# Two attention blocks on one core: a new order of the calls, and the next step's inputs loaded from GpSimd's queue

## The chip, the core and the metric

The kernel runs on one core of a Trainium2 chip. The core has TensorE (PE, matrix products), VectorE (DVE), ScalarE (ACT), GpSimd (POOL) and SyncE (SP, which only issues transfers). Each has its own instruction queue, worked off in order, and they meet by semaphores. The time is the device time of one execution in microseconds; lower is better. The kernel before takes 3697.75 us (median of 3 runs, 3693.33 to 3700.6).

## What is computed

64 samples of 128 rows with 320 channels, and a context of 128 rows with 192 channels for each. Block 0 has 8 heads; the last four context rows are tokens of their own:

```
query, keyt, valt = x @ Wq, enc @ Wk, enc @ Wv        # enc: 124 rows, ca: 4 tokens
hs      = mha(query, keyt, valt)                      # FIRST
ca_hs1  = mha(tokens_as_queries, x, x)                # CA
ca_hs2  = mha(ca_hs1 @ Wq, ca @ Wk_ca, ca @ Wv_ca)    # 4 keys: s4, p4T, hs
x = (hs + ca_hs2) @ Wout + b_out + x
```

Block 1 has 20 heads: `x = attn(ln(x), ln(x)) + x` (SELF), `x = attn(ln(x), context) + x` (CROSS), `x = (a * gelu(g)) @ ff_w2 + ff_b2 + x` with `a, g` the halves of `ln(x) @ ff_w1 + ff_b1`, 1280 channels each. All attention is softmax attention over full rows.

## The kernel before

A pass of the loop handles two samples (G = 2) and the loop runs 33 passes, since the feed-forward part of a pair is done one pass later. A short head before it prepares weights and scales, a tail after it finishes the last pair.

Work on a PSUM bank is a *job*: TensorE fills the bank, and ScalarE and VectorE empty it. The table `BODY` (line 121) gives the order of the jobs of a pass, and the job's number fixes its bank (six banks in turn) and its semaphore values. The names: `ff0` to `ff9` are the 128-channel parts of the first feed-forward product with the gelu on ScalarE; `y0`, `y1` the second product; `Q0T`, `K0T`, `K1T`, `Q1T`, `K2T`, `Q2T` (chunks 0 to 2) the queries and keys of FIRST, SELF and CROSS; `V0`, `V1`, `V2` the values; `S0` to `S27` the raw scores of four heads each, whose row maxima VectorE takes (`maxima`); `mx0` to `mx7` the transposed maxima of a group; `T0` to `T27` the scores again, turned and with the maximum subtracted (`exponents`); `out`, `XT`, `caT` transposed tensors; `vca`, `s4`, `p4T`, `hs` the four-token attention; `mT`, `mB` the extremes of the next step's inputs, for its scales. Units 0 to 3 are CA, 4 to 13 SELF, 14 to 23 CROSS, 24 to 27 FIRST; unit 9 is the first of SELF for the second sample and needs `mx3`.

Each engine's calls are written out by hand in the order of its queue. For a unit n, ScalarE makes two exponentials (`exps`, lines 810 and 811: P in 32 bits, PT in 16 bits), GpSimd subtracts (`low_probabilities`, line 540, called P0 to P27 in the steps), and TensorE multiplies by the values (`attend`). P has two buffers and PT three: `exps(n)` waits for `low_probabilities(n - 2)` and `attend(n - 3)`.

SyncE's `put_low` and `put_split` copy the queries and keys of a chunk from cQ and cK to the stacked forms Q0s, K0s, Qs, Ks, three transfers a chunk (line 406). A SELF chunk first needs GpSimd's `low_split` (line 547). After the last Q1T chunk SyncE loads M4 (`load_products`) and the next pass's inputs (`load_next`, ten transfers on the semaphore `step_loaded`), then goes on to K0T.

VectorE's `extremes_x(i + 1)` (line 1032) waits until all ten transfers of the next step have landed, and it is in VectorE's queue ahead of `low_maxima(i, 3)`:

```
dve.wait_ge(step_loaded, i * LOADS_STEP + LOADS_STEP)
extremes(128, 0, xin[:, :, :], AX.XY)
```

GpSimd's `token_queries` (line 566) ends with a 3.60 us instruction that makes `ca_heads`, which `S0` of the next pass waits for. `deviation` makes 1/sqrt of a variance for the norm of VectorE.

Of the kernel before, what the change touches and what calls it, by code (L numbers as in the profile page):

```python
# [114 lines left out]
def jobs_of(text):  # L115
# [6 lines left out]
    ff0 Q0T0 Q0T1 XT0_0 Q0T2 XT0_1 ff1 K1T0 K1T1 S0 S1 K1T2 Q1T0 S2 S3 mx0 Q1T1 Q1T2 V0_0 mx1 T0 T1  # L122
    ff2 ff3 S4 S5 T2 vca S6 S7 V1_0 T3 S8 S9 mx2 S10 K0T0 T4 S11 T5 S12 S13 T6 V1_1 mx3 T7 caT0 caT1
    T8 mT T9 T10 T11 T12 T13 mB ff4 outT1_0 ff5 ff6 ff7 outT1_1 K0T1 outM1_0 outM1_1 ff8 s4 XT1_0
    XT1_1 ff9 Q2T0 Q2T1 Q2T2 K0T2 S14 S15 y1 S16 S17 S18 V0_1 K2T0 mx4 S19 S20 S21 T14 S22 S23 K2T1
    S24 T15 S25 mx5 T16 S26 T17 T18 T19 T20 p4T T21 mx6 S27 T22 T23 y0 mx7 T24 T25 K2T2 outT2_0 V2_0
    outT2_1 T26 T27 outM2_0 hs0 outM2_1 outT0_0 hs1 V2_1 outM0_0 outT0_1 XT2_0 XT2_1 G outM0_1
# [65 lines left out]
def build(nc, d, out):  # L193
# [4 lines left out]
    with ctx:  # L198
# [182 lines left out]
        def _(sp):  # L381
# [59 lines left out]
            def load_next(i):  # L441
                sp.wait_ge(v_done, v_job(i, LOOP_JOBS, "vca"))
                sp.wait_ge(c16_ready, i + 1)
                sp.wait_ge(xa_ready, i * G + G)
                sp.wait_ge(ca_ready, i + 1)
                sp.wait_ge(vx_ready, i * G + G)
                load_step(i + 1)

            def one_pass(i, stores):
                put_low(i, "Q0T", 0, Q0s, cQ, Q_PARTS)  # L450
# [8 lines left out]
                load_products(i)  # L459
                load_next(i)  # L460
# [4 lines left out]
                put_split(i, "Q2T", 1, Qs, cQ, Q_PARTS)  # L465
                put_split(i, "Q2T", 2, Qs, cQ, Q_PARTS)
                put_low(i, "K0T", 2, K0s, cK, K_PARTS)
                put_next(i, "K2T", 0)
                put_next(i, "K2T", 1)
                put_next(i, "K2T", 2)  # L470
                put_out(i, 0, stores)
                put_out(i, 1, stores)
# [10 lines left out]
            sp.wait_ge(M4_ready, 12)  # L483
            load_step(0)
# [19 lines left out]
        def _(pool):  # L504
# [132 lines left out]
            with nc.Fori(0, STEPS + 1, engines=[pool.engine], hint_back_edge=True) as i:  # L637
                links[0] = 0
                low_split(i, "K1T", 0, cK)
                low_split(i, "K1T", 1, cK)  # L640
                low_context(i)
                low_split(i, "K1T", 2, cK)
                last_bias(i)
# [4 lines left out]
                first_bias(i, 0)  # L648
                first_bias(i, 1)
                zero_bias(i, 0)  # L650
# [7 lines left out]
                low_probabilities(i, 7)  # L658
                low_probabilities(i, 8)
# [7 lines left out]
                x_values(i, 0, OA)  # L667
                low_split(i, "Q2T", 0, cQ)
                low_split(i, "Q2T", 1, cQ)
                low_split(i, "Q2T", 2, cQ)  # L670
                x_values(i, 1, OA)
# [3 lines left out]
                second_bias(i, 0)  # L675
                low_probabilities(i, 17)
                low_probabilities(i, 18)
                second_bias(i, 1)
# [4 lines left out]
                low_probabilities(i, 23)  # L683
                low_probabilities(i, 24)
                low_probabilities(i, 25)
                low_x(i)
                low_probabilities(i, 26)
                low_probabilities(i, 27)
                deviation(i, 2, 0)
# [8 lines left out]
        def _(act):  # L698
# [178 lines left out]
            load_exp_table()  # L877
            assert links[0] == ACT_HEAD_LINKS
            with nc.Fori(0, STEPS + 1, engines=[act.engine], hint_back_edge=True) as i:
# [3 lines left out]
                gelu(i, L, 0)  # L883
                high_chunk(i, "Q0T", 0, cQ, CH0[0], FQ0)
                high_chunk(i, "Q0T", 1, cQ, CH0[1], FQ0)
                high_blocks(i, "XT0_0", hTn, 0)
                high_chunk(i, "Q0T", 2, cQ, CH0[2], FQ0)
                high_blocks(i, "XT0_1", hTn, 1)
                split_context(i)
                gelu(i, L, 1)  # L890
                high_shifted(i, "K1T", 0, cK, 0)
                high_shifted(i, "K1T", 1, cK, 0)
                high_shifted(i, "K1T", 2, cK, 0)
                high_shifted(i, "Q1T", 0, cQ, 3)
                load_exp_table()
                high_maxima(i, 0)
                high_shifted(i, "Q1T", 1, cQ, 3)
                high_shifted(i, "Q1T", 2, cQ, 3)
                first_part(i, "V0", 0, V0, HEADS0, D0, fixed[:, F0:F0 + 1])
                high_maxima(i, 1)  # L900
                exps(i, 0)
                exps(i, 1)
                gelu(i, L, 2)
                gelu(i, L, 3)
                exps(i, 2)
                first_part(i, "V1", 0, V1, HEADS1, D1, V1_FACTOR)
                exps(i, 3)
                high_maxima(i, 2)
                high_chunk(i, "K0T", 0, cK, CH0[0], FK0)
                exps(i, 4)  # L910
                exps(i, 5)
                exps(i, 6)
                first_part(i, "V1", 1, V1, HEADS1, D1, V1_FACTOR)
                high_maxima(i, 3)
                exps(i, 7)
# [3 lines left out]
                exps(i, 11)  # L919
                exps(i, 12)  # L920
                exps(i, 13)
                gelu(i, L, 4)
                high_out(i, 1, 0)
                gelu(i, L, 5)
                gelu(i, L, 6)
                gelu(i, L, 7)
                high_out(i, 1, 1)
                high_chunk(i, "K0T", 1, cK, CH0[1], FK0)
                gelu(i, L, 8)
                next_factors(i, L)  # L930
# [12 lines left out]
                exps(i, 14)
                high_chunk(i, "K2T", 1, cK, CH1[1], FK2)
# [24 lines left out]
                high_blocks(i, "XT2_1", hT3, 1)  # L969
                high_tokens(i, L)  # L970
# [8 lines left out]
        def _(dve):  # L979
# [373 lines left out]
            with nc.Fori(0, STEPS + 1, engines=[dve.engine], hint_back_edge=True) as i:  # L1353
# [686 lines left out]
```

## Time and profile before

| | |
|---|---|
| median of 3 runs | 3697.75 us (3693.33 to 3700.6) |
| the profiled execution | 3700.3 us, its span 3698.4 us |
| instructions | 114778 |
| busy | PE 93%, PEld 75%, ACT 67%, DVE 61%, POOL 56% |
| chain that ended last | PE 44%, issue 20%, POOL 11%, DVE 7%, SPq 6%, ACT 5%, DMA 5% |
| mean granted TensorE clock | 0.956 |

Times are in us from the span's start unless marked ns. PE is matmuls, PEld the loads of their stationary operand, which run beside them. "SPq", "POOLq" are the queues in which transfers are issued. The chain is the work followed back from the last instruction. The idle time of an engine is listed with the work that ended it.

### The profile page before, as it was taken

The numbers are of one execution on the slowest core, as the hardware profiler recorded it, in microseconds if no ns is written. First come the engines' busy times: TensorE is split into PE (matmuls) and PEld (weight loads), VectorE is DVE, ScalarE is ACT, GpSimd is POOL, SyncE is SP. The second block draws the span as 40 slices with busy tenths as digits, with TensorE's granted clock in tenths as the row PEclk, the third lists the DMA queues.
The fourth block names the chain that finished last, engine by engine and source line by source line (L and its number), as shares of the span: only waits on it lengthen the run. The fifth ranks groups of instructions, "written<-read, shape, count | busy, mean of one in ns | idle before, by whom it ended". The sixth has DMA issues, their size and how long they took to land.

```text
span 3698.4 us, 114778 instructions
## 1 busy us (share of the span) xinstructions
PE 3427.4 (93%) x38842; PEld 2788.6 (75%) x38842; DVE 2269.9 (61%) x5540; ACT 2494.6 (67%) x4428; POOL 2070.6 (56%) x2307
## 2 busy tenths in 40 slices
PE   7899999999999999999999999999999999999999
PEld 7677787777777777777777777787777777777777
DVE  6566666566566656666655666665566666556665
ACT  3576676767767676776767677676767767676774
POOL 1565555556655555655555566555556655555664
PEclk6899999999999999999999999999999999999999
DMA  5211111221111122111112211111221111112111
GB/s 185 56 42 44 40 43 48 50 53 46 47 44 42 45 50 52 46 47 42 43 46 50 52 46 47 42 43 46 50 52 46 47 42 43 45 50 52 46 47 26
DMA packets 316267, 183.06 MB, mean 49 GB/s; under 512 B 50107, under 2 KB 315379, under 8 KB 315507
## 3 DMA queue, kind: packets, MB, share of 16 engines
q1 hardware_dynamic: 303936, 173.93, 18.5%
q8 instruction: 367, 6.01, 0.7%
q10 hardware_dynamic: 11955, 3.04, 0.4%
q14 instruction: 9, 0.07, 0.0%
HBM read 70.59 MB, written 24.67 MB: 26 GB/s over the span
## 4 chain that ended last, share of the span: by engine, by line
PE 44%; issue 20%; POOL 11%; DVE 7%; SPq 6%; ACT 5%; DMA 5%; POOLq 1%; ACTq 1%; DVEq 0%
PE bank L1487 41%; SPq L406 5%; DMA Qs<-cQ 5%; DVE mx L1104 4%; PE bank L1514 2%; ACT PT L811 2%; POOL rstd L598 2%; POOL cK L547 1%; POOL cQ L547 1%; ACT L794 1%; POOL c L592 1%; ACT P L810 1%; POOL X L517 1%; POOL rstd L597 1%; PE bank L1609 1%
## 5 line engine op out<-in xcount | busy, mean ns | idle before, releaser
L540 POOL TENSOR_TENSOR PT<-P,PT 128x512 f16<-128x512 f32 (+1 forms) x924 | 1066.9, 1156 | 808.5 <-ACT PT L811 806.2
L1487 PE MATMUL bank<-hT,w_ff_w 128*128 128x256 f16 x5440 | 644.0, 273 | 29.3 <-DVE G L1018 29.3
L1104 DVE TENSOR_REDUCE mx<-bank 128x4 f32<-128x512 f32 (+1 forms) x924 | 588.5, 682 | 115.7 <-PE bank L1487 108.3
L1487 PEld LDWEIGHTS bank<-hT,w_ff_w 128*128 128x128 f16 x5440 | 518.3, 98 | 100.5 <-DVE G L1018 41.0
L1487 PE MATMUL bank<-mxs,pick 84*128 84x128 f16 (+1 forms) x3696 | 513.6, 223 | 0.0
L1183 DVE SCALAR_TENSOR_TENSOR F<-bank,ff_b,gate 128x256 f32<-128x256 f32 x340 | 160.0, 481 | 435.9 <-ACT gate L794 435.9
L1487 PE MATMUL bank<-w_ff,F 128*128 128x320 f32 x1360 | 418.4, 443 | 1.3 <-DVE F L1183 1.3
L1487 PEld LDWEIGHTS bank<-mxs,pick 84*128 84x128 f16 (+1 forms) x3696 | 380.6, 105 | 4.0
L1487 PE MATMUL bank<-Ks,Qs 96*128 96x128 f16 x2640 | 236.0, 235 | 148.3 <-DMA Qs<-cQ 144.3
L1487 PEld LDWEIGHTS bank<-V,PT 128*128 128x128 f16 (+1 forms) x9504 | 336.2, 96 | 48.7 <-issue 23.5
L1487 PE MATMUL bank<-Qs,Ks 96*128 96x128 f16 x2640 | 359.3, 219 | 11.2 <-DVE mxs L1113 7.3
L1487 PE MATMUL bank<-V,PT 128*128 128x17 f16 (+1 forms) x9504 | 352.2, 172 | 0.0
L1487 PEld LDWEIGHTS bank<-Ks,Qs 96*128 96x128 f16 x2640 | 175.4, 105 | 219.3 <-issue 188.1
L794 ACT ACTIVATE gate<-bank,ff_b,scale 128x256 f32<-128x256 f32 x340 | 184.0, 562 | 211.1 <-PE bank L1487 172.7
L810 ACT ACTIVATE P<-bank,log_p,held 128x512 f32<-128x512 f32 x330 | 253.6, 768 | 78.8 <-PE bank L1487 44.4
L597 POOL TENSOR_TENSOR rstd<-mv,eps 128x1 f32<-128x1 f32 x198 | 44.7, 226 | 467.5 <-DVE mv L1171 467.5
L1487 PEld LDWEIGHTS bank<-w_ff,F 128*128 128x128 f32 x1360 | 239.9, 190 | 78.9 <-issue 6.5
L1487 PEld LDWEIGHTS bank<-Qs,Ks 96*128 96x128 f16 x2640 | 252.1, 98 | 30.3 <-DVE mxs L1113 22.7
L810 ACT ACTIVATE P<-bank,log_p,exp_self 128x512 f32<-128x512 f32 x330 | 254.8, 772 | 19.6 <-POOL PT L540 9.8
L811 ACT ACTIVATE PT<-bank,log_p,exp_self 128x512 f16<-128x512 f32 x330 | 253.8, 769 | 0.0
L811 ACT ACTIVATE PT<-bank,log_p,held 128x512 f16<-128x512 f32 x330 | 252.3, 765 | 0.0
L1005 DVE TENSOR_SCALAR whole<-bank,q_factor,qk_b 128x256 f32<-128x256 f32 (+1 forms) x297 | 157.4, 539 | 124.8 <-ACT cQ L723 89.7
(290 smaller groups left out, 7310.6 us busy)
## 6 DMA issues: line engine op xcount, KB each, us to landing
Qs<-cQ SPq DMA_DIRECT2D x402, 64.0 KB, 2.6
Ks<-scratch_k SPq DMA_DIRECT2D x99, 160.0 KB, 4.6
Ks<-cK SPq DMA_DIRECT2D x198, 64.0 KB, 2.6
Q0s<-cQ SPq DMA_DIRECT2D x198, 60.0 KB
K0s<-cK SPq DMA_DIRECT2D x198, 60.0 KB
xin<-in_x SPq DMA_DIRECT2D x34, 320.0 KB, 3.5
out<-X SPq DMA_DIRECT2D x64, 160.0 KB, 1.8
xT<-in_xT SPq DMA_DIRECT2D x68, 128.0 KB, 2.1
```

The source lines that it names most:

```text
L406: sp.dma_start(dst[y * e:(y + 1) * e, at:at + heads, :], src[0:rows[k], part, k, :])\
L540: nc.gpsimd.tensor_tensor(PT[0:keys, n % PT_SLOTS, 1, :], P[0:keys, n % P_SLOTS, :], PT[0:keys, n % PT_SLOTS, 0, :], ALU.subtract).then_in ...
L547: nc.gpsimd.tensor_tensor(dst[0:r, 1, k, :], whole[0:r, m % 3, :], dst[0:r, 0, k, :], ALU.subtract)\
L597: link(i, nc.gpsimd.tensor_tensor(rstd[:, j, b:b + 1], mv[:, j, b, 1:2], eps[:, :], ALU.add))
L598: nc.gpsimd.tensor_tensor(rstd[:, j, b:b + 1], rstd[:, j, b:b + 1], minus_half[:, :], ALU.pow)\
L794: nc.scalar.activation(gate[:, t % 2, :], bank[:, 0:GS], ACT.Gelu, scale=scale[:, 1:2], bias=ff_b[:, FFT + t:FFT + t + 1]).then_inc(a_done, 1)
L810: nc.scalar.activation(P[0:keys, n % P_SLOTS, :], bank[0:keys, :], ACT.Exp, bias=log_p[0:keys, :], scale=by)
L811: nc.scalar.activation(PT[0:keys, n % PT_SLOTS, 0, :], bank[0:keys, :], ACT.Exp, bias=log_p[0:keys, :], scale=by).then_inc(a_done, 1)
L1005: nc.vector.tensor_scalar(whole[0:r, m % 3, :], bank[0:r, 0:GS], q_factor[0:r, :], qk_b[0:r, c + k:c + k + 1], ALU.mult, ALU.add).then_inc ...
L1104: nc.vector.tensor_reduce(mx[:, g % 2, 4 * u:4 * u + 4], bank[:, :].rearrange("p (h s) -> p h s", h=4)[:, :, 0:keys], axis=AX.X, op=ALU.ma ...
L1183: nc.vector.scalar_tensor_tensor(out=F[:, t, :], in0=bank[:, GS:2 * GS], scalar=ff_b[:, t:t + 1], in1=gate[:, t % 2, :], op0=ALU.add, op1= ...
L1487: return nc.tensor.matmul(o, lhsT, rhs, start=start, stop=stop)
```

## The change

- `BODY` has another order, and the calls of TensorE, ScalarE, VectorE and GpSimd follow it. A pass begins with Q0T0, Q0T1, S0, S1 ahead of ff0. ff4, K0T0 and vca stand ahead of S4, where vca stood two jobs behind it and ff4 and K0T0 farther back. K0T1, K0T2, V0_1, s4, K2T0 and K2T1 come earlier; so do the calls of `low_x`. `split_context` is ScalarE's first call of a pass, and the early load of the exponential table moves to the pass's end.
- On GpSimd `token_queries` stands ahead of the last two `deviation` calls, and `last_bias`, `first_bias` and `low_context` ahead of the first `low_split`.
- The ten input loads of the next step are issued by GpSimd between `low_probabilities(i, 7)` and `(i, 8)`, with the waits that SyncE had before them; the first step's ten in GpSimd's head. SyncE loads M4 first in a pass, puts K2T0 between two Q2T chunks, and stores the result before K2T1 and K2T2.
- ScalarE waits for `low_ready` once ahead of the loop.

```diff
 BODY = jobs_of("""
...
+    Q0T0 Q0T1 S0 S1 ff0 Q0T2 XT0_0 XT0_1 ff1 V0_0 mx0 K1T0 K1T1 T0 S2 K1T2 Q1T0 S3 ff2 Q1T1 ff3 ff4
+    Q1T2 K0T0 mx1 T1 vca S4 S5 V1_0 T2 S6 S7 T3 S8 S9 mx2 S10 K0T1 T4 T5 S11 V1_1 T6 S12 T7 S13 caT0
+    mx3 T8 caT1 T9 T10 T11 s4 K0T2 T12 mT T13 V0_1 outT1_0 ff5 outM1_0 outT1_1 ff6 outM1_1 mB XT1_0
+    ff7 K2T0 XT1_1 ff8 Q2T0 K2T1 Q2T1 Q2T2 ff9 S14 S15 S16 S17 y1 S18 S19 mx4 S20 S21 S22 T14 S23
+    S24 T15 S25 mx5 T16 p4T T17 T18 T19 T20 S26 T21 mx6 S27 T22 T23 y0 outT2_0 mx7 K2T2 T24 T25
+    outM2_0 outT2_1 V2_0 T26 T27 hs0 outM2_1 outT0_0 hs1 V2_1 outM0_0 outT0_1 XT2_0 XT2_1 G outM0_1
 """)
...
             def one_pass(i, stores):
+                load_products(i)
                 put_low(i, "Q0T", 0, Q0s, cQ, Q_PARTS)
...
-                load_products(i)
-                load_next(i)
                 put_low(i, "K0T", 0, K0s, cK, K_PARTS)
...
+            def load_step(i):
+                for half in (0, 64):
+                    nc.gpsimd.dma_start(xT[half:half + 64, 0, :], d["xT"][i, 128:192, :]).then_inc(step_loaded, 16)
+                    nc.gpsimd.dma_start(cT[half:half + 64, 0, :], d["cT"][i, 128:192, :]).then_inc(step_loaded, 16)
+                nc.gpsimd.dma_start(xT[:, 1, :], d["xT"][i, 0:128, :]).then_inc(step_loaded, 16)
+                nc.gpsimd.dma_start(xT[:, 2, :], d["xT"][i, 192:320, :]).then_inc(step_loaded, 16)
+                nc.gpsimd.dma_start(cT[:, 1, :], d["cT"][i, 0:128, :]).then_inc(step_loaded, 16)
+                nc.gpsimd.dma_start(ca32[:, :], d["caG"][i, :, :]).then_inc(step_loaded, 16)
+                nc.gpsimd.dma_start(carep[:, :, :], d["carep"][i, :, :].rearrange("(k p) n -> p k n", p=96)).then_inc(step_loaded, 16)
+                nc.gpsimd.dma_start(xin[:, :, :], d["x"][i, :, :, :].rearrange("g s c -> s g c")).then_inc(step_loaded, 16)
+
+            def load_next(i):
+                pool.wait_ge(v_done, v_job(i, LOOP_JOBS, "vca"))
+                pool.wait_ge(c16_ready, i + 1)
+                pool.wait_ge(xa_ready, i * G + G)
+                pool.wait_ge(ca_ready, i + 1)
+                pool.wait_ge(vx_ready, i * G + G)
+                load_step(i + 1)
...
             nc.gpsimd.memset(M4_part[:, :, :, :], 0.0).then_inc(M4_clear, 1)
             pool.wait_ge(consts_loaded, CONSTS)
+            pool.wait_ge(M4_ready, 12)
+            load_step(0)
...
                 low_probabilities(i, 7)
+                load_next(i)
                 low_probabilities(i, 8)
...
+                token_queries(i)
                 deviation(i, 0, 0)
                 deviation(i, 0, 1)
-                token_queries(i)
...
+                split_context(i)
                 high_chunk(i, "Q0T", 0, cQ, CH0[0], FQ0)
                 high_chunk(i, "Q0T", 1, cQ, CH0[1], FQ0)
+                gelu(i, L, 0)
...
                 maxima(i, 12)
                 maxima(i, 13)
-                normalise(i, 1)
                 extremes_x(i + 1)
+                copy_hT(i, "caT0", 0, CH0)
+                low_maxima(i, 3)
                 extremes_context(i + 1)
...
                 attend(i, 6)
                 exponents(i, 9)
                 exponents(i, 10)
+                attend(i, 7)
                 exponents(i, 11)
+                scores4(i)
+                attend(i, 8)
```

## Rows read from the trace of the kernel before

**Rows 1.** The page: busy time of each engine, with instructions.

```profile
PE 3427.4 (93%) x38842; PEld 2788.6 (75%) x38842; DVE 2269.9 (61%) x5540; ACT 2494.6 (67%) x4428; POOL 2070.6 (56%) x2307
```

**Rows 2.** Windows: one pass, then the stretch behind a stop; granted clock in column PEclk.

```profile
core 0: us, PE busy (x) PEld busy (x) DVE busy (x) ACT busy (x) POOL busy (x), PEclk, DMA share, GB/s
1908.65:2017.00 108.35, 101.53 (x1166) 82.49 (x1167) 66.56 (x163) 74.26 (x132) 61.76 (x69) 0.95 0.19 46
1965.00:1973.00 8.00, 8.00 (x45) 5.30 (x46) 3.25 (x6) 3.17 (x4) 1.15 (x1) 0.50 0.20 52
```

**Rows 3.** Waits, whole kernel: us, times, longest.

```profile
PE bank L1487 <- DMA Qs<-cQ: 144.3, 49, 5.0
```

**Rows 4.** Time line of TensorE: start, us, work [idle before].

```profile
1941.50 1.92 PE L1487 MATMUL bank<-hT,w_ff_w 128*128 128x256 f16 x16 [0.76 <-DVE G L1018]
...
1957.01 3.66 PE L1487 MATMUL bank<-hT,w_ff_w 128*128 128x256 f16 x32
1964.99 1.03 PE L1487 MATMUL bank<-Ks,Qs 96*128 96x128 f16 x8 [4.33 <-DMA Qs<-cQ]
...
1966.81 2.40 PE L1487 MATMUL bank<-w_Wv_ca,carep 96*64 96x320 f32 x4
1969.13 1.03 PE L1487 MATMUL bank<-Ks,Qs 96*128 96x128 f16 x8
...
1990.06 1.91 PE L1487 MATMUL bank<-hT,w_ff_w 128*128 128x256 f16 x16
1991.81 0.75 PE L1487 MATMUL bank<-V,PT 128*128 128x17 f16 x24
...
1994.82 0.71 PE L1487 MATMUL bank<-c,w_Wk 128*120 128x256 f16 x5
```

**Rows 5.** Time line of SyncE's queue, one pass.

```profile
1946.32 7.52 SPq L406 DMA_DIRECT2D Q0s<-cQ  x9
...
1960.81 5.75 SPq L406 DMA_DIRECT2D Qs<-cQ  x9
...
1970.05 0.56 SPq L384 DMA_DIRECT2D xT<-in_xT  x1
...
1975.45 0.40 SPq L391 DMA_DIRECT2D xin<-in_x  x1
```

**Rows 6.** Time line of all engines around the start of a pass.

```profile
1943.80 0.61 POOL L574 TENSOR_TENSOR ca<-ca,next_factor 96x256 f32<-96x256 f32 x1
...
1945.28 0.83 ACT L732 ACTIVATE cQ<-bank,fixed 120x256 f16<-120x256 f32 x2
```

**Rows 7.** Time line of ScalarE: first exponential of two units; table load.

```profile
1976.35 0.78 ACT L810 ACTIVATE P<-bank,log_p,exp_self 128x512 f32<-128x512 f32 x1 [0.31 <-POOL PT L540]
...
1977.69 0.78 ACT L810 ACTIVATE P<-bank,log_p,exp_self 128x512 f32<-128x512 f32 x1
...
1990.46 1.28 ACT L794 ACT_TABLE_LOAD   x1
```

**Rows 8.** Time line of GpSimd (P7), and its groups by line.

```profile
1982.37 1.15 POOL L540 TENSOR_TENSOR PT<-P,PT 128x512 f16<-128x512 f32 x1 [0.62 <-ACT PT L811]
...
L540 POOL TENSOR_TENSOR PT<-P,PT 128x512 f16<-128x512 f32 (+1 forms) x924 | 1066.9, 1156 | 808.5 <-ACT PT L811 806.2
L547 POOL TENSOR_TENSOR cQ<-whole,cQ 128x256 f16<-128x256 f32 (+1 forms) x198 | 131.0, 669 | 121.2 <-DVE whole L1005 121.2
```

**Rows 9.** Time line of VectorE; then the tile xin: its waits, time to landing.

```profile
1979.77 0.81 DVE L1030 TENSOR_REDUCE ext_wide<-xin 128x1 f32<-128x640 f32 x1
...
1981.60 0.28 DVE L1113 SCALAR_TENSOR_TENSOR mxs<-bank,mxs 20x128 f16<-20x128 f32 x1
1981.92 0.42 DVE L1121 COPY whole<-bank 120x256 f32<-120x256 f32 x1
...
  DMA xin<-in_x: 12.9, 19
...
DMA to landing us min/median/max: 2.8/3.5/4.8
```

More of the change, by code:

```diff
@@ L121 @@
 BODY = jobs_of("""
[L122 to L127, printed above, removed]
+    Q0T0 Q0T1 S0 S1 ff0 Q0T2 XT0_0 XT0_1 ff1 V0_0 mx0 K1T0 K1T1 T0 S2 K1T2 Q1T0 S3 ff2 Q1T1 ff3 ff4
[4 more added lines that the diff above has]
+    outM2_0 outT2_1 V2_0 T26 T27 hs0 outM2_1 outT0_0 hs1 V2_1 outM0_0 outT0_1 XT2_0 XT2_1 G outM0_1
 """)
@@ L670, in _ @@
                 low_split(i, "Q2T", 2, cQ)
+                second_bias(i, 0)
+                low_x(i)
+                x_values(i, 0, OA)
                 x_values(i, 1, OA)
@@ L1448, in _ @@
                 result(i, L, 0)
+                low_out(i, 2, 0)
                 low_maxima(i, 7)
-                normalise(i, 4)
+                low_chunk(i, "K2T", 2, cK, CH1[2], FK2)
                 normalise(i, 5)
-                low_chunk(i, "K2T", 2, cK, CH1[2], FK2)
-                low_out(i, 2, 0)
+                residual(i, 2, 0)
+                low_out(i, 2, 1)
                 low_part(i, "V2", 0, V2, HEADS1, D1, fixed[:, F2:F2 + 1])
-                low_out(i, 2, 1)
+                norm(i, 2, 0)
                 normalise(i, 6)
-                residual(i, 2, 0)
                 whole_heads(i, 0)
@@ L1838, in _ @@
                 scores(i, 10)
-                chunk(i, "K0T", 0, "Wk", c16, PASSES_C, AT0, CH0)
+                chunk(i, "K0T", 1, "Wk", c16, PASSES_C, AT0, CH0)
                 exponents(i, 4)
+                exponents(i, 5)
+                attend(i, 2)
                 scores(i, 11)
-                attend(i, 2)
-                exponents(i, 5)
-                scores(i, 12)
-                scores(i, 13)
+                values1(i, 1)
                 attend(i, 3)
                 exponents(i, 6)
-                values1(i, 1)
                 attend(i, 4)
+                scores(i, 12)
+                exponents(i, 7)
+                scores(i, 13)
+                attend(i, 5)
+                turn_ca(i, 0)
                 turn_maxima(i, 3)
-                exponents(i, 7)
-                turn_ca(i, 0)
+                exponents(i, 8)
                 turn_ca(i, 1)
-                attend(i, 5)
-                exponents(i, 8)
-                extremes_turned(i, L)
                 attend(i, 6)
@@ L1859, in _ @@
                 exponents(i, 10)
+                attend(i, 7)
                 exponents(i, 11)
+                scores4(i)
+                attend(i, 8)
+                chunk(i, "K0T", 2, "Wk", c16, PASSES_C, AT0, CH0)
+                attend(i, 9)
                 exponents(i, 12)
-                attend(i, 7)
+                extremes_turned(i, L)
                 exponents(i, 13)
-                extremes_everywhere(i, L, 2)
-                attend(i, 8)
-                ff(i, L, 4)
-                attend(i, 9)
+                attend(i, 10)
@@ L1868, in _ @@
+                values(i, "V0", 1, "Wv")
                 turn_out(i, 1, 0)
-                attend(i, 10)
                 ff(i, L, 5)
                 attend(i, 11)
-                ff(i, L, 6)
                 attend(i, 12)
                 attend(i, 13)
+                out_proj(i, 1, 0)
+                turn_out(i, 1, 1)
+                ff(i, L, 6)
+                out_proj(i, 1, 1)
+                extremes_everywhere(i, L, 2)
+                turn_norm(i, 1, 0)
                 ff(i, L, 7)
-                turn_out(i, 1, 1)
@@ L1911, in _ @@
                 exponents(i, 16)
+                shares4(i)
+                exponents(i, 17)
                 attend(i, 14)
-                scores(i, 26)
-                exponents(i, 17)
                 exponents(i, 18)
                 exponents(i, 19)
+                exponents(i, 20)
+                scores(i, 26)
                 attend(i, 15)
-                exponents(i, 20)
-                shares4(i)
                 exponents(i, 21)
@@ L1926, in _ @@
                 scores(i, 27)
-                exponents(i, 22)
                 ff_part(i, 0, 5, 7)
                 attend(i, 19)
+                exponents(i, 22)
                 ff_part(i, 0, 7, 8)
```

232 lines of the change are left out of this document (106 added, 126 removed).

## The prediction

> **What bounds the kernel now.** I read the page first. TensorE is busy for 3427.4 of 3698.4 us, every other engine for 56 to 67% [rows 1], and no single other engine can be the bound on average; what matters is where TensorE stops. One loop pass (two samples) lasts 108.35 us and there are 33 of them, all alike [rows 2]. The waits then say why TensorE stops: its largest idle group by far is the first SELF scores waiting for the DMAs that stack Qs, 144.3 us over 49 times [rows 3]. The time line shows one such stop: ff2 and ff3 end at 1960.66, the scores `S4` start at 1964.99, 4.33 us later [rows 4]. The granted clock shows a second cost: 0.95 on the mean of a pass, but 0.50 (the 1.2 GHz level) from 1965 to 1973, right behind the stop [rows 2]. So the stop costs 4.33 us and a part of the 8 us behind it.
>
> Its cause is SyncE's queue. It issues 9 Q0s, then 9 Ks and 9 Qs transfers nearly without a pause from 1946.32 on; the first Qs one goes out at 1960.81, and S4 follows 4.2 us later, three issues and a landing [rows 5]. After them come the M4 load and the ten input loads, whose issues fill 1970.05 to 1975.85, 5.8 us [rows 5].
>
> **What the new order gains.** Take t = 0 at the start of the first TensorE job of a pass (1941.50 before). Before, TensorE reaches S4 at 19.16 and gets it at 23.49. The change puts ff4, K0T0 and vca ahead of S4. By the rows they take 1.75 (from the start of one ff to the next work), under 0.71 and 2.3 us [rows 4], some 4.6, so TensorE arrives at 19.16 + 4.6 = 23.8. The transfers come earlier too: Q0T0 and Q0T1 now precede ff0, and on ScalarE only the 1.6 us of `split_context` precede their eviction, which I place at 1944.1 instead of 1945.28 [rows 6]. SyncE then starts its chain of 21 issues 1.2 us sooner, and the data are there at 23.5 - 1.2 = 22.3. The stop is gone: what comes late next is nothing here; the cover is 1.5 us. If the chain were no earlier, S4 would still be ready at 23.5.
>
> The move of `token_queries` ahead of the last two deviations costs nothing by my count: it starts at 1943.80 [rows 6] and could start about 8 us earlier, when the second deviation of CROSS is made; the two deviations it passes come up to 2 us later, but the norms that use them stand behind the last residual on VectorE anyway. It lets S0 and S1 run right behind Q0T1. If it were not earlier, S0 would wait some 6 us.
>
> Next I follow ScalarE, the slowest of the chain T1 to T13, since one exponent pair takes 1.35 us there [rows 7]. T1 is full at 23.8 - 2.3 = 21.5; a table load of 1.28 and one unit end at 24.1. TensorE has T2 full at 23.8 + 0.5 (S4, S5) + 1.1 (V1_0) + 0.5 = 25.9, so units 2 and 3 end at 28.6; mx2 and K0T1 (0.6), units 4 and 5: 31.9; V1_1 (0.4), units 6 and 7: 35.05. GpSimd ends P7 (the low half of unit 7, 1.16 us) at 36.2. If nothing else stood there, unit 13 would end at 43.7, P13 at 44.9 and `attend(13)` at 45.2. Before, attend(13) ends at 1992.4, t = 50.9 [rows 4]. By then the new order has done K0T1, K0T2, V0_1 and s4 in addition (0.55, 0.55, 0.7, 0.8) and lacks ff6 and mB (1.9): 0.7 us more. **Gain: 5.7 + 0.7 = 6.4 us a pass.** The stretch behind the attention is reordered too, but its waits are small (TensorE is busy for 101.5 of the 108.35 us of a pass [rows 2], and this stop is 4.3 of the 6.8 missing), so I take it at nothing, between -1 and +1 us.
>
> **What the moved loads cost.** The ten loads leave SyncE, where they held nobody up (the next put there, K0T0, is not due), and go to GpSimd between P7 and P8. The five waits ahead of them are met by then. Two things follow.
>
> First, GpSimd is paced there at 1.35 us a unit and works 1.16 of it [rows 7, 8]. Whatever time X the ten issues hold it, P8 comes X later, and ScalarE's unit 10 and attend(8) wait for it.
>
> Second, and dearer: VectorE's `extremes_x(i + 1)` waits for all ten loads of the next step, and in its queue stand behind it the copy of caT0, `low_maxima(3)` and everything later. `exponents(9)` on TensorE waits for low_maxima(3), and in TensorE's queue everything waits behind exponents(9). In the kernel before, the loads were issued independently of GpSimd at 1970 to 1976, and VectorE came to them at 1979.77, with waits of 12.9 us in all [rows 9]. Now they start only when P7 is done. The chain is: P7 ends at 36.2; ten issues, X; the last lands 3.1 us after its issue (3.5 less 0.4 of issue) [rows 5, 9]; extremes_x 0.72, the copy of caT0 0.6, low_maxima 0.3 [rows 9]. exponents(9) is released at 40.9 + X, where TensorE comes to it at about 35.5. Behind it are 0.5 for the scores, 5 units of 1.35, K0T2's eviction 0.35, P13 1.2 and attend 0.3: attend(13) ends at 50.0 + X instead of 45.2. **Loss: 4.8 + X.** TensorE again stands still, now for 5.4 + X us, so the half clock comes back; behind it are some 7 us of TensorE work under a chain of 9.1 us, in which it mostly hides. I take 1.0 us for it, from 0 to 2.6.
>
> **X** is in no row, since GpSimd issues no DMA before. From below: 0, if only its sequencer were held. Then SyncE's price for the same ten, 5.8 us. From above: ten times GpSimd's PT subtraction, 11.6 us [rows 8]. I take the mean GpSimd instruction, 2070.6 us / 2307 = 0.90 us [rows 1], so X = 9.0: its own programs cost 0.67 to 1.16 for tiles of the size of these loads [rows 8], so an instruction of GpSimd that has to address 96 to 128 partitions is nearest to these.
> The Trainium skill, "DMA: Bandwidth & Descriptors", section "Latency and other measured facts", gives a DMA of GpSimd about 1 us to its first byte, spent in emitting descriptors by software, against about 600 ns for SyncE's; by that, as an estimate, X would be 10 us and the kernel 33 us later than by my sum. [...]
>
> **Sum.** Per pass: -6.4 + (4.8 + 9.0) + 1.0 = +8.4 us; times 33 = +277 us. The head changes by a little (one set of loads moves to GpSimd there, too: X less SyncE's 5.8 us at the most, so up to 6 us once), taken as 0. Against the profiled execution's span of 3698.4 that is 3975; that execution took 3700.3 us, 0.07% above the median of 3697.75, so the forecast is 3976 us.
>
> **Rivals.**
> - *GpSimd issues as fast as SyncE.* X = 5.8: +5.2 us a pass, +172, 3870 us. For it: both only hand over descriptions of transfers. Against it: GpSimd's instructions over 128 partitions cost 0.67 us and more [rows 8]. Around it I put X from 3 to 8. Chance 0.23.
> - *GpSimd's engine is not held at all, faster.* The decisive place is the queue position behind P7, its price 4.8 + X + 1.0 against the gain of 6.4, so it decides at X = 0.6 us for all ten. At X = 0 it is -0.6 us a pass; with the clock term at 0 it is -1.6, -53 us, 3645 us. In this case VectorE's wait is a bare landing time that TensorE partly covers with T8, caT1 and attend 6. For it: SyncE's issues take 0.40 to 0.56 us [rows 5] with no engine behind them held. Chance 0.14.
> - *The change does not remove the old stop.* SyncE's 27 issues remain, and if its chain starts no earlier and ff4, vca do not cover, 4.3 us stay: 3976 + up to 140 = 4116. Against it: cover and earlier start each suffice alone. Chance 0.04.
> - *Within 0.2%* needs gain and loss to cancel, X between 0.4 and 0.8 us with the clock term as taken. Chance 0.03.
>
> **How the numbers follow.** The forecast (X from 8 to 12) has 0.56. Its own span is 3940 to 4065. With X of 5.8 the time is 3870 and with 11.6 it is 4062; the remaining order is good for 33 us each way. The range that leaves out no more than 2 in 10 takes in most of the first rival: 3830 to 4090. Below it lie the faster and the even case and a small X (0.19 together), above it the third rival at 4116 in part. Faster by over 0.2%: 0.14; within 0.2% (about what a measurement of this kernel can tell from no change): 0.03; slower: 0.83.
>
> **What would show it.** In the new profile: the wait of the Ks/Qs scores for DMA Qs<-cQ nearly gone (right about the gain; if it stays over 2 us a pass, the third rival). GpSimd's ten DMA issues between P7 and P8 of a pass, 9 us long. VectorE's ext_wide waiting for DMA xin for 8 us or more a pass, where it was 12.9 / 33 = 0.4 [rows 9]. TensorE waiting for mxs (low_maxima) for 10 us or more, once a pass, with the granted clock at 0.5 behind that and no longer behind vca. A pass of about 116.8 us. The prediction is wrong if the ten issues take under 3 us or if P7 is done much earlier than 36 us into the pass, so that VectorE does not wait.

## The result, and the profile after

The changed kernel takes 3983.93 us (median of 4 runs, 3982.61 to 3984.84) where the kernel before takes 3699.18 in the same comparison (3693.33 to 3702.44): a ratio of 1.0771, 95% interval 1.0753 to 1.079, so slower. The forecast was 3976 with a range of 3830 to 4090. The profiled execution took 3984.84 us, its span 3983.1, its mean granted clock 0.918, where it was 0.956.

The page of the changed kernel, busy time of each engine, and the chain that ended last:

```profile
PE 3460.6 (87%) x38842; PEld 2862.6 (72%) x38842; DVE 2310.5 (58%) x5540; ACT 2530.0 (64%) x4428; POOL 2273.3 (57%) x2647
...
PE 35%; issue 31%; POOL 25%; DVE 3%; ACT 2%; DMA 1%; POOLq 1%; ACTq 0%; DVEq 0%; SPq 0%
```

TensorE's busy time grows by 33 us only [rows 1], the span by 285; its share falls from 93% to 87%. GpSimd's busy time grows by 203 us and its instructions by 340, which are the 34 times ten DMA issues: they hold the engine and are counted on it. The chain now goes through GpSimd for 25% of the span, where it was 11%.

Waits of the whole kernel (engine, line, what ended it: us, times, longest):

```profile
...
PE bank L1500 <- DVE mxs L1126: 364.8, 33, 14.5
DVE ext_wide L1043 <- DMA xin<-in_x: 357.5, 34, 14.2
```

and the wait that led the list before [rows 3]:

```profile
PE bank L1500 <- DMA Qs<-cQ: 1.6, 5, 0.4
```

The old stop is gone, 144.3 us to 1.6. Two new waits stand in its place, each once a pass: TensorE for `low_maxima`'s mxs, 364.8 / 33 = 11.1 us, and behind that VectorE for the load of xin, 357.5 us in 34 waits, 10.5 on the mean, where it was 12.9 in 19 [rows 9].

One pass of TensorE's time line, from its first job (start, us, work [idle before]):

```profile
1974.11 1.96 PE L1500 MATMUL bank<-x,w_Wq 128*120 128x256 f16 x16 [0.62 <-DVE G L1031]
...
1995.75 1.29 PE L1500 MATMUL bank<-w_Wv_ca,carep 96*64 96x320 f32 x4
1996.97 0.62 PE L1500 MATMUL bank<-Ks,Qs 96*128 96x128 f16 x8
...
2009.13 0.45 PE L1500 MATMUL bank<-V,PT 128*128 128x17 f16 x12
2020.41 0.29 PE L1500 MATMUL bank<-Qs,Ks 96*128 96x128 f16 x1 [10.83 <-DVE mxs L1126]
...
2023.26 2.71 PE L1500 MATMUL bank<-M,whole 120*128 120x32 f32 x12
```

With t = 0 at 1974.11, `S4` runs at t = 22.9 with no wait before it; attend 6 at 2009.13 is the last work; `exponents(9)` starts at t = 46.3 after 10.83 us of standing still. SyncE's queue shows that the transfers of Q0s and Qs (nine each) did come earlier by the pass, at t = 3.9 and 18.4 instead of 4.8 and 19.3 [rows 4, 5]:

```profile
1978.00 7.42 SPq L406 DMA_DIRECT2D Q0s<-cQ  x9
...
1992.55 5.91 SPq L406 DMA_DIRECT2D Qs<-cQ  x9
```

GpSimd's time line over the same stretch: P7, the first and the last of the ten issues, P8, P9, P13.

```profile
2009.17 1.15 POOL L529 TENSOR_TENSOR PT<-P,PT 128x512 f16<-128x512 f32 x1 [0.18 <-ACT PT L822]
2010.27 0.62 POOL L580 DMA_DIRECT2D xT<-in_xT  x1
...
2015.34 0.74 POOL L587 DMA_DIRECT2D xin<-in_x  x1
2016.10 1.17 POOL L529 TENSOR_TENSOR PT<-P,PT 128x512 f16<-128x512 f32 x1
2023.08 1.16 POOL L529 TENSOR_TENSOR PT<-P,PT 128x512 f16<-128x512 f32 x1 [5.81 <-ACT PT L822]
...
2031.65 1.16 POOL L529 TENSOR_TENSOR PT<-P,PT 128x512 f16<-128x512 f32 x1 [0.28 <-ACT PT L822]
```

P7 ends at 2010.3, t = 36.2. The issues follow at once, each 0.53 to 0.74 us long, and P8 can start only when the last is issued: 5.8 us. VectorE's queue shows what waits for the landing (`ext_wide` is `extremes_x`, `whole` the copy of caT0, `mxs` `low_maxima(3)`), and the tile xin the time from issue to landing:

```profile
2018.69 0.82 DVE L1043 TENSOR_REDUCE ext_wide<-xin 128x1 f32<-128x640 f32 x1 [10.53 <-DMA xin<-in_x]
2019.43 0.41 DVE L1134 COPY whole<-bank 120x256 f32<-120x256 f32 x1
...
2020.07 0.28 DVE L1126 SCALAR_TENSOR_TENSOR mxs<-bank,mxs 20x128 f16<-20x128 f32 x1
```

```profile
DMA to landing us min/median/max: 3.1/3.3/5.5
```

The 10.53 us of VectorE end 2.6 us after GpSimd's last issue has ended; 1.4 us later mxs is started, and TensorE goes on when it is done.

Windows of the changed kernel: one pass from P8 to P8, then three stretches around the stop (us, busy time of each engine, granted clock in column PEclk, DMA share):

```profile
core 0: us, PE busy (x) PEld busy (x) DVE busy (x) ACT busy (x) POOL busy (x), PEclk, DMA share, GB/s
1900.32:2016.10 115.78, 101.60 (x1162) 83.98 (x1162) 67.79 (x162) 75.42 (x132) 67.74 (x79) 0.93 0.18 43
2010.00:2021.00 11.00, 0.59 (x6) 0.60 (x7) 2.25 (x6) 0.52 (x1) 7.15 (x12) 0.66 0.35 103
2021.00:2025.00 4.00, 4.00 (x42) 4.00 (x39) 0.59 (x3) 2.79 (x4) 1.73 (x2) 0.50 0.00 0
2025.00:2033.00 8.00, 8.00 (x91) 7.21 (x91) 3.08 (x10) 5.48 (x9) 4.04 (x4) 0.65 0.28 44
```

A pass takes 115.8 us here, 116.3 on the mean of the 32 distances between two passes, where the same count over the kernel before gives 107.8: 8.5 a pass. The clock is 0.50 (the 1.2 GHz level) right behind the stop. With 0.66 over the 11 us from 2010 and 0.65 over the 8 us from 2025, the low level held for 7.5 us of the first window (its last 0.6 us already on `exponents(9)`), for the 4 us of the second window and for 5.6 us more: of 17.1 us at half clock, 10.2 lie on work. Before, it was about 7 us a pass.

### The profile page after: what moved, and what is told of

Its sections match the earlier page's. It is cut to its first block, busy times and chain, and to the rows that moved or that the text cites. A ratio compares the mean times of both kernels' runs of the same rounds, so it can differ in the third digit from the quotient of the medians.

```text
span 3983.1 us, 114786 instructions
## 1 busy us (share of the span) xinstructions
PE 3460.6 (87%) x38842; PEld 2862.6 (72%) x38842; DVE 2310.5 (58%) x5540; ACT 2530.0 (64%) x4428; POOL 2273.3 (57%) x2647
## 4 chain that ended last, share of the span: by engine, by line
PE 35%; issue 31%; POOL 25%; DVE 3%; ACT 2%; DMA 1%; POOLq 1%; ACTq 0%; DVEq 0%; SPq 0%
PE bank L1500 33%; POOL PT L529 11%; DVE mx L1117 2%; POOL XB L506 1%; POOL XA L506 1%; PE bank L1527 1%; DMA xin<-in_x 1%; POOL ca_heads L568 1%; POOL cQ L536 1%; POOL rstd L606 1%; POOL cK L536 1%; POOL c L600 1%; POOL rstd L605 1%; PE bank L1622 1%; ACT P L821 1%
## 5 line engine op out<-in xcount | busy, mean ns | idle before, releaser
L1500 PE MATMUL bank<-Qs,Ks 96*128 96x128 f16 x2640 | 422.1, 242 | 364.9 <-DVE mxs L1126 364.8
L1500 PE MATMUL bank<-mxs,pick 84*128 84x128 f16 (+1 forms) x3696 | 576.3, 236 | 0.0
L1500 PEld LDWEIGHTS bank<-hT,w_ff_w 128*128 128x128 f16 x5440 | 526.8, 98 | 65.7 <-issue 6.5
L1500 PEld LDWEIGHTS bank<-Qs,Ks 96*128 96x128 f16 x2640 | 282.5, 109 | 380.5 <-DVE mxs L1126 379.7
L1500 PEld LDWEIGHTS bank<-mxs,pick 84*128 84x128 f16 (+1 forms) x3696 | 404.9, 112 | 4.5
L805 ACT ACTIVATE gate<-bank,ff_b,scale 128x256 f32<-128x256 f32 x340 | 192.0, 565 | 213.6 <-PE bank L1500 212.3
L536 POOL TENSOR_TENSOR cQ<-whole,cQ 128x256 f16<-128x256 f32 (+1 forms) x198 | 132.3, 668 | 304.3 <-DVE whole L1018 304.3
L782 ACT ACTIVATE hTn<-bank 128x384 f16<-128x384 f32 x330 | 158.5, 491 | 122.0 <-PE bank L1527 122.0
L1043 DVE TENSOR_REDUCE ext_wide<-xin 128x1 f32<-128x640 f32 x34 | 27.9, 820 | 357.5 <-DMA xin<-in_x 357.5
```

The lines of the kernel that those rows point to most:

```text
L536: nc.gpsimd.tensor_tensor(dst[0:r, 1, k, :], whole[0:r, m % 3, :], dst[0:r, 0, k, :], ALU.subtract)\
L782: nc.scalar.activation(dst[:, 0:3, b * S:(b + 1) * S], bank[:, 0:3 * S].rearrange("p (k s) -> p k s", k=3), ACT.Copy, scale=scaled).then_i ...
L805: nc.scalar.activation(gate[:, t % 2, :], bank[:, 0:GS], ACT.Gelu, scale=scale[:, 1:2], bias=ff_b[:, FFT + t:FFT + t + 1]).then_inc(a_done, 1)
L1500: return nc.tensor.matmul(o, lhsT, rhs, start=start, stop=stop)
```

## The experiments

All are timed against the kernel before: the order alone, the loads alone, the extremes later and the half clock behind the long stop in one comparison (before 3695.39 us), the other four in a second (before 3695.14). "A pass" is a difference of medians divided by 33, or the distance between two passes where that is said.

### The order alone

The changed kernel's order, with the ten loads back on SyncE, right behind the last Q1T chunk.

```diff
+            def load_next(i):
+                sp.wait_ge(v_done, v_job(i, LOOP_JOBS, "vca"))
...
                 put_split(i, "Q1T", 2, Qs, cQ, Q_PARTS)
+                load_next(i)
                 put_low(i, "K0T", 0, K0s, cK, K_PARTS)
...
                 low_probabilities(i, 7)
-                load_next(i)
                 low_probabilities(i, 8)
```

> The new order of all calls, but the ten input loads (head and loop) issued by SyncE again, behind the last Q1T chunk. The changed kernel's pass has 33 x 3.2 us more than my sum with the measured 5.85 us of issues. Theory A (the rest is the half clock behind TensorE's wait, some 4 us a pass instead of the 1.0 taken; the order is worth the 6.4 us forecast): both go with the wait, 3490 us (3460 to 3530). Theory B (the clock term is 1.0 as taken and the order is worth only about 3.2 us a pass): 3600 us (3570 to 3630). The wait of VectorE for xin should be under 1 us a pass in both.

Measured: 3521.39 us (3518.34 to 3531.45), ratio 0.9537 (0.9514 to 0.9561). It beats both kernels and lies in the range of theory A. Page; TensorE's wait for mxs; P7 and P13 on GpSimd; a window of one pass:

```profile
PE 3341.5 (95%) x38842; PEld 2753.5 (78%) x38842; DVE 2305.6 (65%) x5540; ACT 2523.7 (72%) x4428; POOL 2078.0 (59%) x2307
```

```profile
PE bank L1489 <- DVE mxs L1115: 18.2, 33, 1.2
```

```profile
2092.50 1.16 POOL L540 TENSOR_TENSOR PT<-P,PT 128x512 f16<-128x512 f32 x1 [0.18 <-ACT PT L811]
...
2101.30 1.16 POOL L540 TENSOR_TENSOR PT<-P,PT 128x512 f16<-128x512 f32 x1 [0.18 <-ACT PT L811]
```

```profile
1889.68:1991.59 101.91, 97.69 (x1162) 80.36 (x1162) 67.69 (x163) 75.32 (x133) 62.12 (x70) 1.00 0.20 49
```

TensorE is 95% busy, the wait for mxs has fallen from 364.8 us to 18.2, and P13 follows 8.80 us after P7 (start to start), where it is 22.48 in the changed kernel. A pass is 101.9 us here with the full clock. So the order is worth 174 us (5.3 a pass), and the place of the ten issues costs 3983.93 - 3699.18 + 174.0 = 458.8 us, 13.9 a pass. The loss is all theirs. Theory A had the order at 6.4, which is 1.1 too much.

### The loads alone

The kernel before in its own order, with the ten loads on GpSimd behind P7.

```diff
-                load_next(i)
                 put_low(i, "K0T", 0, K0s, cK, K_PARTS)
...
                 low_probabilities(i, 7)
+                load_next(i)
                 low_probabilities(i, 8)
```

> The order of before, with only the ten input loads moved to GpSimd's queue behind P7. P7 ends at t = 42.0 of a pass there, 5.85 us of issues, 3.1 of landing and 2.1 of VectorE's work release exponents(9) at 53.1 instead of 40.7: 12.4 us. Theory A (clock term about 3 to 4 us more): 3698 + 33 x (12.4 + 3) = 4206 us (4160 to 4240). Theory B (clock term 1.0 or less): 4110 to 4140 us. If the loads were not what costs, it would be near 3700.

Measured: 4203.11 us (4200.55 to 4205.99), ratio 1.1381 (1.1362 to 1.14), as theory A had it (4206). VectorE's wait for xin, and TensorE's two stops of one pass:

```profile
DVE ext_wide L1030 <- DMA xin<-in_x: 407.8, 34, 15.6
```

```profile
2098.09 1.03 PE L1487 MATMUL bank<-Ks,Qs 96*128 96x128 f16 x8 [4.05 <-DMA Qs<-cQ]
...
2126.15 0.47 PE L1716 MATMUL bank<-ident,ext_wide 128*128 128x128 f32 x1 [12.05 <-DVE V L1024]
```

The old stop stays at 4.05 us and the new one of 12.05 us comes in addition, here ahead of `mT`. What ends it is not the extremes but VectorE's eviction of V1_1 (line 1024): it stands behind them in VectorE's queue and empties the bank that `mT` fills. The loads cost 507.7 / 33 = 15.4 us a pass in the old order and 13.9 in the new: the two parts act nearly apart from each other.

### The issues by half

The changed kernel with five of the ten loads issued by SyncE behind Q1T and five by GpSimd in the old place, the latter on a semaphore of their own, which each consumer waits for as well.

```diff
+        step_loaded, pool_loaded = sem("step_loaded"), sem("pool_loaded")
...
                 put_split(i, "Q1T", 2, Qs, cQ, Q_PARTS)
+                load_next(i)
                 put_low(i, "K0T", 0, K0s, cK, K_PARTS)
```

> The changed kernel with five of the ten loads (four half tiles of xT and cT, one of xT) issued by SyncE behind its last Q1T chunk, and five (with xin last) by GpSimd in the same place, on a semaphore of its own. GpSimd's part takes 3.05 us instead of 5.85. Theory A (exponents(9) is released at 40.9 + X, slope 1 in X): the pass is 2.8 us shorter plus some 0.8 of the clock term, 3984 - 119 = 3865 us (3840 to 3895). Theory B (the start behind P7 and the landing set it, and the issues hardly): 3984 to 3960 us.

Measured: 3890.19 us (3888.25 to 3891.19), ratio 1.0525 (1.0506 to 1.0544), in the range of theory A. GpSimd's first and last issue and P8, and TensorE's wait for mxs:

```profile
2075.46 0.64 POOL L587 DMA_DIRECT2D xT<-in_xT  x1
...
2077.83 0.74 POOL L591 DMA_DIRECT2D xin<-in_x  x1
2078.59 1.16 POOL L535 TENSOR_TENSOR PT<-P,PT 128x512 f16<-128x512 f32 x1
```

```profile
PE bank L1508 <- DVE mxs L1134: 273.5, 33, 11.3
```

Five issues hold GpSimd for 3.1 us instead of 5.8, 2.7 less; the kernel is shorter by 93.7 / 33 = 2.84 a pass, and TensorE's wait by (364.8 - 273.5) / 33 = 2.77. So the time of the issues goes one to one into the pass. That is the slope of X in the sum, shown.

### The issues at another place in the queue

The changed kernel with the ten issues ahead of P1.

```diff
+                load_next(i)
                 low_probabilities(i, 1)
...
                 low_probabilities(i, 7)
-                load_next(i)
                 low_probabilities(i, 8)
```

> The changed kernel with GpSimd's ten loads ahead of P1 instead of behind P7. They can start when vca is emptied, t = 23.4 of a pass, are issued by 29.3 and landed by 32, ahead of VectorE's extremes_x at 33.9, so no wait for xin. What is left is that P1 ends at 30.5: attend(1) and with it TensorE wait some 4.2 us, and a low-clock stretch adds 1 to 2.5. 3521 + 33 x 6.2 = 3725 us (3670 to 3760). If GpSimd held for 5.85 us cost its whole length wherever it stands, it would be 3521 + 33 x (5.85 + 2.2) = 3787 us; if only the place ahead of extremes_x counted, near 3521.

Measured: 3713.93 us (3711.54 to 3715.38), ratio 1.0049 (1.0032 to 1.0067), in the expected range. First and last issue and the next work of GpSimd, and what TensorE waits for:

```profile
2079.93 0.62 POOL L580 DMA_DIRECT2D xT<-in_xT  x1 [0.87 <-DVE mx L1117]
...
2085.23 0.74 POOL L587 DMA_DIRECT2D xin<-in_x  x1
2085.99 2.27 POOL L529 TENSOR_TENSOR PT<-P,PT 128x512 f16<-128x512 f32 x2
```

```profile
PE bank L1500 <- POOL PT L529: 176.5, 66, 9.1
```

The landing is out of the way, since the issues are done at 2086 and VectorE comes to the extremes, without a wait, at 2096. What is left against the order alone is (3713.93 - 3521.39) / 33 = 5.8 us a pass. It now comes out as a wait of TensorE for PT, 176.5 / 33 = 5.3 us a pass, of which 4.94 for P1's, with a granted clock of 0.50 in the 4.8 us behind that one (2087.20 to 2092.00). So the 5.8 are a stop and some half clock; that they equal the time of the ten issues was not tested at this place by changing their number. Moving the issues by seven low parts saves 270 us, and still loses the whole gain of the order.

### The extremes later in VectorE's queue

The changed kernel, VectorE's `extremes_x` and `extremes_context` behind K0T2's low chunk, just ahead of the diagonal that uses them, so that neither the copy of caT0 nor `low_maxima(3)` waits for the landing.

```diff
                 maxima(i, 13)
-                extremes_x(i + 1)
                 copy_hT(i, "caT0", 0, CH0)
                 low_maxima(i, 3)
-                extremes_context(i + 1)
                 copy_hT(i, "caT1", 1, CH0)
...
                 low_chunk(i, "K0T", 2, cK, CH0[2], FK0)
+                extremes_x(i + 1)
+                extremes_context(i + 1)
                 diagonal(i, L, 2)
```

> The changed kernel with VectorE's two extremes calls behind the eviction of K0T2 (just ahead of diagonal), so that low_maxima(3) no longer stands behind the loads; GpSimd still issues them between P7 and P8. What is left is the time for which GpSimd is held: P8 ends at 43.2 instead of 37.9, attend(13) some 5.3 us later than with free loads, and a shorter low-clock stretch, 1 to 3 us. Theory A: 3490 + 33 x (5.3 + 2) = 3730 us (3690 to 3770). Theory B (order worth less): 3600 + 33 x 6 = 3800 us. If the place in VectorE's queue did not matter, it would stay at 3984 us.

Measured: 3828.45 us (3824.58 to 3831.94), ratio 1.0364 (1.0346 to 1.0383). It gains 155.5 us, 4.7 a pass, where the theory had 3730, 3 us a pass more. TensorE's two waits of a pass, and what VectorE does there:

```profile
2052.46 0.49 PE L1500 MATMUL bank<-V,PT 128*128 128x17 f16 x12 [4.58 <-POOL PT L529]
...
2057.46 0.47 PE L1729 MATMUL bank<-ident,ext_wide 128*128 128x128 f32 x1 [2.22 <-DVE ext_wide L1043]
```

```profile
2055.60 0.48 DVE L1024 SCALAR_TENSOR_TENSOR cK<-bank,fixed,cK 80x256 f16<-80x256 f32 x1 [1.81 <-ACT cK L743]
2056.01 0.81 DVE L1043 TENSOR_REDUCE ext_wide<-xin 128x1 f32<-128x640 f32 x1
```

The wait for the landing is gone, but I had made a new one: `mT` needs `ext_wide`, which now stands behind the eviction of K0T2, and that in turn waits 1.81 us for ScalarE. TensorE pays 2.22 us there, besides the 4.58 for P8. The direction of the theory holds; its number missed by 98 us, at least in part by a wait that I did not follow. So I read the 4.7 as a lower bound of what the wait in VectorE's queue costs.

### The half clock, behind the long stop

The changed kernel with 44 matmuls of 512 columns ahead of TensorE's wait for mx3, written to the bank of `T9`, which `exponents(9)` then overwrites: TensorE does useless work instead of standing still.

```diff
+                if n == 9:
+                    for _ in range(FILL):
+                        mm(bank[:, :], w16["ff_w1"][:, 0, 0, 0:128], w16["ff_w1"][:, 0, 0, 0:512])
```

> The changed kernel with 44 matmuls of 512 columns on constant weights in the bank of T9, ahead of TensorE's wait for low_maxima(3), some 9.5 us of work in a wait of 10.8 us; the bank is overwritten behind them. No dependency gets shorter: only the clock behind the wait can change. Theory A: the granted clock stays at 1.00 there and the pass is 3 to 4 us shorter, 3865 us (3840 to 3895). Theory B (clock term 1.0): 3950 us (3935 to 3985).

Measured: 3922.37 us (3913.1 to 3932.84), ratio 1.0625 (1.0595 to 1.0655), between the two expectations. P7 and P13 in a pass, and windows of two passes, the first with the full clock:

```profile
2082.13 1.16 POOL L530 TENSOR_TENSOR PT<-P,PT 128x512 f16<-128x512 f32 x1 [0.18 <-ACT PT L823]
...
2101.52 1.16 POOL L530 TENSOR_TENSOR PT<-P,PT 128x512 f16<-128x512 f32 x1 [0.18 <-ACT PT L823]
```

```profile
1868.14:1980.73 112.59, 107.37 (x1206) 84.41 (x1206) 67.77 (x162) 75.12 (x132) 67.62 (x79) 1.00 0.18 45
2431.75:2547.07 115.32, 110.00 (x1206) 86.36 (x1206) 67.88 (x163) 75.45 (x132) 67.64 (x79) 0.97 0.18 43
```

The pass average hides two kinds. 21 of the 32 passes have a granted clock of 0.99 or 1.00 and take 113.0 us on the mean; the other 11 have a low stretch behind the filled wait and take 116.0, about as in the changed kernel. So the half clock costs 116.3 - 113.0 = 3.3 us a pass, and the run shows 1.9 because the matmuls prevent it in two passes of three. With the full clock P13 follows P7 by 19.39 us; 19.39 - 8.80 = 10.6 is what the issues, the landing and VectorE's chain cost without the clock. In the changed kernel it is 22.48, 3.1 more. These are single passes. On the mean of the full-clock passes the distance is 19.4 here and 9.1 in the order alone, which makes 10.3, and 22.7 over all passes of the changed kernel, 3.3 more; the full-clock passes themselves differ by 113.0 - 101.9 = 11.1. So 10.6 is good to some half a microsecond. The passes were sorted by their clock, not chosen at random, so their mean is an estimate; the P7 to P13 distance gives the same size.

### The half clock, behind the old stop

The same in the kernel before: 17 such matmuls in the bank of `S4` ahead of the wait for Qs.

```diff
+                if n == 4:
+                    bank = j_next(i, LOOP_JOBS, f"S{n}")
+                    for _ in range(FILL):
+                        mm(bank[:, :], w16["ff_w1"][:, 0, 0, 0:128], w16["ff_w1"][:, 0, 0, 0:512])
```

> The kernel before with 17 matmuls of 512 columns on constant weights in the bank of S4, ahead of TensorE's wait for the stacked Qs: 3.7 us of work in the old wait of 4.33. Nothing gets ready sooner; only the clock can change. If the half clock behind the old stop costs what it costs behind the new one (2.2 us a pass by e4_busy_wait): 3695 - 73 = 3622 us (3600 to 3640). If it hides under ScalarE's chain there: 3680 to 3700 us.

Measured: 3664.24 us (3659.05 to 3682.92, 6 runs), ratio 0.9923 (0.9901 to 0.9946), again between the expectations. The wait that the matmuls fill, and windows of two passes that follow each other:

```profile
PE bank L1488 <- DMA Qs<-cQ: 14.6, 36, 1.0
```

```profile
1851.93:1957.60 105.67, 101.39 (x1179) 81.76 (x1179) 66.23 (x163) 74.86 (x134) 61.86 (x70) 1.00 0.20 47
1957.60:2067.35 109.75, 105.41 (x1179) 85.11 (x1179) 66.30 (x163) 74.10 (x132) 61.72 (x69) 0.95 0.18 46
```

The second of these passes at the place of its low stretch, time line and window:

```profile
1958.81 0.42 PE L1722 MATMUL bank<-ident,ext_wide 128*128 128x128 f32 x1 [1.80 <-DVE V L1025]
...
1959.00:1964.00 5.00, 5.00 (x66) 4.99 (x65) 1.57 (x6) 2.00 (x3) 2.17 (x2) 0.50 0.01 3
```

The wait that ends there over the whole kernel, here and in the kernel before:

```profile
PE bank L1722 <- DVE V L1025: 48.4, 33, 2.1
...
PE bank L1716 <- DVE V L1024: 9.7, 16, 1.2
```

22 of the 32 passes run at full clock and take 105.7 us, 2.1 less than the 107.8 of the kernel before; the other ten take 108.8, more than before. The whole run therefore shows 0.94 a pass. So the clock behind the old stop costs at least some 2.1 us, with the same reserve about sorted passes. Two things in the trace belong to this. Behind the filled wait the granted clock is 1.00 in all 33 passes; the low stretch of the ten begins 18 to 22 us after the first of the useless matmuls, close behind `mT`. And `mT` now waits for VectorE's eviction of V1_1, which stands behind `extremes_x` and its wait for xin (52.5 us in the whole kernel, where it was 12.9): (48.4 - 9.7) / 33 = 1.2 us a pass. The pass that runs faster up to there comes to the next step's loads before they have landed, and loses part of what the clock gives; that is why 2.1 is a lower bound. Why the clock falls behind `mT` in ten of the passes and not in the others is open: the idle time ahead of `mT` is 1.2 to 2.1 us in the ten and 0.7 to 2.0 in the others.

### `token_queries` last again

The first experiment's kernel with one call moved back on GpSimd.

```diff
                 deviation(i, 2, 1)
-                token_queries(i)
                 deviation(i, 0, 0)
                 deviation(i, 0, 1)
+                token_queries(i)
```

> The new order with the loads on SyncE (run e1_order_sync), with token_queries behind the last two deviations on GpSimd again, as before the change. Its 5.7 us then start when the last deviation is done, and S0, now the third job of a pass, waits about 6.2 us for ca_heads, with 1 to 2 us for the clock: 3521 + 33 x 7.7 = 3775 us (3720 to 3800). If that move were worth nothing, 3521 us.

Measured: 3768.88 us (3758.97 to 3782.57), ratio 1.0204 (1.0169 to 1.0239), in the expected range: 247.5 us more than with the call early, 7.5 a pass. TensorE's wait for `ca_heads`:

```profile
PE bank L1489 <- POOL ca_heads L579: 198.1, 32, 6.2
```

The wait itself is 6.2 us a pass; the mean clock falls from 0.982 to 0.955 with it. The new table BODY, with S0 and S1 at the start of a pass, is good only together with this move; without it the new order would be slower than the kernel before.

## Why the prediction held, and where it was off

The time was off by 8 us of 3984, and the mechanism was the one forecast. But of the terms of the sum, three were mis-sized, and their errors cancelled; that the time agrees to 8 us is luck.

- *The old stop goes.* Right: 144.3 us to 1.6. The margin was smaller than argued. TensorE came to S4 at t = 22.9, not 23.8, since ff4, K0T0 and vca shifted it by 3.7 us, not 4.6: the 2.3 us for vca were read from the stretch at half clock behind the old stop [rows 2, 4], and at full clock it takes 1.2. The transfers: the first Qs issue at 1992.55 plus the 4.18 us that it took before from there to S4 [rows 4, 5] is t = 22.6, not 22.3. The cover is some 0.2 us instead of 1.5 (22.86 against 22.62).
- *The gain of the order, 6.4 a pass.* Measured 5.3 by the medians, 5.4 by the distance between passes. The term that was too large is the 5.7 us at attend(13). It was to end at t = 45.2 where it ended at 50.9 in the one pass read; on the mean of the passes from the second on it ends at 50.4 before and at 46.2 in the order alone, 4.2 us earlier. The other 1.2 us come out behind it, where 0.7 was forecast. By full-clock passes the order is worth 105.7 - 101.9 = 3.8 us, somewhat under the old stop of 4.33, and the clock that went with the stop at least 2.1; of their sum of 5.9 the first experiment keeps 5.4, as some of its passes still have a low stretch (the mean distance is 102.3 us). I had not split the gain this way.
- *`token_queries` early.* Right, and not idle: "if it were not earlier, S0 would wait some 6 us"; it waits 6.2, and the pass is 7.5 longer.
- *P7 at t = 36.2.* Right to 0.1 us.
- *Place behind P7, landing, VectorE: 4.8 + X.* The form was right: half the issues give the slope of one, and P7 to P13 grows by 10.3 to 10.6 us at full clock, where 4.8 and the measured X of 5.8 make 10.6. `exponents(9)` starts at t = 46.3, where 40.9 + 5.8 gives 46.7. The small difference is the landing, which is 2.6 us after the end of the last issue, not 3.1.
- *X = 9.0.* Wrong, and this is the step that failed: I took GpSimd's mean instruction and its programs over 96 to 128 partitions as the nearest rows. An issue on GpSimd does not process the tile. It took 0.53 to 0.74 us, 5.8 for the ten, which is SyncE's price for the same ten, the second of the values from below. 3.2 us too much. The first rival (chance 0.23) had X right.
  The Trainium skill, "Perfetto Trace Analysis", section "DMA Instruction — SWDGE (GPSIMD)", says that the profiled end of such an issue is the end of descriptor generation, not of the movement; the trace agrees: 0.74 us for xin's issue and 3.3 us to its landing. The 1 us to the first byte that the forecast quoted is no price for the hold of the queue: by it X would have been 10 us, and it was 5.8.
- *The half clock, 1.0 (0 to 2.6).* Too small: 3.3 us, outside its bounds. I took "some 7 us of TensorE work under a chain of 9.1" and reasoned that it hides. But the low clock lies on 10.2 us of work, and the first of that work, `exponents(9)` to `exponents(11)`, s4 and K0T2, stands in or ahead of the chain itself: P13 comes 3.1 us later than with the filled wait.

So the forecast's -6.4 + 13.8 + 1.0 = +8.4 came out as -5.4 + 10.6 + 3.3 = +8.5. The first rival's 3870 us, which had the right X, misses by 114 us because it carried the small clock term along. The rest of the order, counted as nothing between -1 and +1, was not measured by itself. In the head the first P0 starts at 131.7 us in the changed kernel and at 132.3 in the order alone, so the head's loads on GpSimd delay nothing there.

Of the marks that the prediction gave: the wait for Qs gone, VectorE's wait over 8 us, TensorE's over 10 with the clock at 0.50 behind it and a pass of about 116.8 (116.3) were all found; the ten issues of 9 us were not.

## What to carry to other kernels

A DMA issue in GpSimd's queue is an instruction there: the ten began when P7 was done, and they held P8 for their own 5.8 us. Before moving loads to a queue with computing in it, follow both: who is paced by that engine (here some 5.8 us a pass at either place), and which in-order queue waits for the landing, for the wait reaches all that stands behind it (another 4.8 and the clock). Two parts of a change that go together can have opposite signs, here -174 and +459 us; try each alone, for the good half of this one beats both kernels at 3521 us.

Price a stop of TensorE as its length plus what the half clock behind it does to the chain that starts there, and size that term by itself: two terms wrong by 2 to 3 us in opposite directions look like a good forecast.

## What the hardware showed that I had not expected

- GpSimd issues plain DMAs of 64 to 128 partitions in 0.53 to 0.74 us each, as fast as SyncE's ten from the first to the last (5.8 us [rows 5]), and the time is on GpSimd, which computes nothing meanwhile.
- The half clock cost 3.3 us a pass behind a stop of 10.8 us and at least 2.1 behind one of 4.3. Useless matmuls in the long wait kept the full clock in 21 of 32 passes. In the short one they kept it behind the stop in all 33, but in ten it then fell some 20 us later, behind a wait of 1.8 us in the pass shown.
